# Operands, low-rank terms and bank copies moved between the products of a seven-product fp32 kernel

### What does this kernel compute?

```
# x: (8, 256, 1024) fp32; F = 2752, rank 16
gate = x @ W_gate.T + 0.5 * (x @ A_gate[id].T) @ B_gate[id].T
up   = x @ W_up.T   + 0.5 * (x @ A_up[id].T) @ B_up[id].T
act  = silu(gate) * up
x    = x + act @ W_down.T + 0.5 * (act @ A_down[id].T) @ B_down[id].T
logits = x @ Wr.T + 5 * one_hot(language)
gates  = softmax of the two largest logits, 0 elsewhere
h      = x @ A.T                      # 8 experts x rank 16
x      = x + x @ W.T + 2 * sum over experts of gates * (h @ B.T)
```

### What does the change do?

The order of the list changes in both stages: (0,3) with its term 12 goes behind (1,4), and the entries of pairs 2 and 3, TAIL, LOGITS, GATES and EXPERT move by a product or two. Each operand of x is made one product later. The low-rank weights of pairs 1 and 2 are split at the term 12 of pair 1 and at TAIL. At the start, the low-rank loads and the load of the second weight tile go ahead of part of x, and the weights of (0,5) are made before the loop. At the end of the first half, the ordering of the low-rank weights and operand 5 move behind the last bank copy.

```diff
@@ schedule
     at = products((0, 1), (0, 2), (1, 1), (1, 2), (0, 5), (1, 5), (0, 6), (1, 6), (0, 7)) + terms(0, 11, 22)
-    at += products((1, 7), (0, 4)) + terms(0, 21) + products((0, 3)) + terms(0, 12)
+    at += products((1, 7), (0, 4)) + terms(0, 21)
     if stage == GATE:
-        at += products((1, 4), (2, 1), (1, 3), (2, 2), (2, 5), (2, 6)) + terms(1, 11, 22, 21, 12)
-        at += products((3, 1)) + [("TAIL", 2, 0)] + products((2, 7), (3, 2)) + terms(2, 11, 22)
-        at += products((2, 4)) + terms(2, 21) + products((2, 3)) + terms(2, 12)
+        at += products((1, 4), (0, 3)) + terms(0, 12) + products((2, 1), (1, 3), (2, 2), (2, 5), (2, 6))
+        at += terms(1, 11, 22, 21, 12) + products((2, 7), (3, 1)) + [("TAIL", 2, 0)] + products((2, 4), (3, 2))
+        at += terms(2, 11, 22, 21) + products((2, 3)) + terms(2, 12)
     else:
-        at += terms(1, 11, 22) + products((1, 4)) + terms(1, 21) + products((2, 1)) + [("LOGITS", 1, 0)]
-        at += products((1, 3)) + terms(1, 12) + products((2, 2), (2, 5)) + [("GATES", 2, 0)] + products((2, 6), (2, 3))
-        at += [("EXPERT", 2, 0)] + products((2, 7)) + [("EXPERT", 2, 1)] + products((2, 4)) + terms(2, 11, 22, 12, 21)
-        at += products((3, 1), (3, 2))
+        at += terms(1, 11, 22) + products((1, 4)) + terms(1, 21) + products((0, 3)) + terms(0, 12)
+        at += [("LOGITS", 1, 0)] + products((2, 1))
+        at += products((1, 3)) + terms(1, 12) + products((2, 2), (2, 5)) + [("GATES", 2, 0)]
+        at += products((2, 6), (2, 3), (2, 7)) + [("EXPERT", 2, 0)] + products((2, 4)) + [("EXPERT", 2, 1)]
+        at += products((3, 1)) + terms(2, 11, 22, 12, 21) + products((3, 2))
...
-PREPARE = {(0, 1): 6, (1, 1): 7, (0, 5): 4, (0, 6): 3}
+PREPARE = {(0, 2): 6, (1, 2): 7, (1, 5): 4, (1, 6): 3}
@@ SyncE, the first loads
             load(0, 2, w_gu[0])
+            of = load_ranks(0)
             for k in range(KH):
                 load_x(0, 1, k)
-            of = load_ranks(0)
+            load(0, 3, w_gu[1])
             for k in range(KH, KT):
                 load_x(0, 1, k)
-            load(0, 3, w_gu[1])
...
@@ ScalarE, end of the first half
                             if j == 4:
                                 round_w(half + 1, GATE, *first[2])
-                                order_ranks(half + 1)
-                                round_xs(half + 1, GATE, 5)
...
                         if p == PAIRS[OUT] - 1 and half + 1 < HALVES:
                             round_w(half + 1, GATE, *first[3])
+                            order_ranks(half + 1)
+                            round_xs(half + 1, GATE, 5)
@@ VectorE, ahead of the loop
             split_w(0, GATE, *first[2])
-            x_sums(0, GATE, 5)
             split_w(0, GATE, *first[3])
+            weight_sum(0, GATE, 0, 5)
+            x_sum(0, GATE, 5, 0)
+            split_w(0, GATE, *first[WRING])
+            x_sum(0, GATE, 5, 1)
             split_xs(0, GATE, 5)
@@ VectorE, end of the first half
                             if j == 4:
-                                split_step(half + 1, GATE, 2)
-                                split_xs(half + 1, GATE, 5)
+                                split_w(half + 1, GATE, *first[2])
...
                 if half + 1 < HALVES:
-                    split_step(half + 1, GATE, 3)
+                    split_w(half + 1, GATE, *first[3])
+                    for n in (2, 3):
+                        for p, j in SUMS[GATE][n]:
+                            weight_sum(half + 1, GATE, p, j)
+                    split_xs(half + 1, GATE, 5)
```

More of the change, by code:

```diff
@@ L1010, in _ @@
             order_ranks(0)
+            round_w(0, GATE, *first[WRING])
             round_xs(0, GATE, 5)
@@ L1025, in _ @@
                             copy(buf(0, 1, 0), bank_a(0)).then_inc(a_read, 1)
-                        round_next(half, GATE, STEP[GATE][(p, j)])
+                        if half or (p, j) != first[0]:
+                            round_next(half, GATE, STEP[GATE][(p, j)])
                         if (p, j) in PREPARE:
@@ L1031, in _ @@
                             round_lb(half, 0)
[L1032 to L1035, removed]
                         elif j == 5 and p >= 3:
@@ L1042, in _ @@
                     elif kind == "TAIL":
+                        round_lb(half, 2)
                         act_tail(half)
@@ L1047, in _ @@
                     elif j == 12 and p:
+                        if p == 1:
+                            round_lb(half, 1)
                         sc.wait_ge(d_read, g + 1)
@@ L1450, in _ @@
             split_w(0, GATE, *first[2])
-            x_sums(0, GATE, 5)
             split_w(0, GATE, *first[3])
+            weight_sum(0, GATE, 0, 5)
+            x_sum(0, GATE, 5, 0)
+            split_w(0, GATE, *first[WRING])
+            x_sum(0, GATE, 5, 1)
             split_xs(0, GATE, 5)
-            for n in range(WRING):
+            for n in range(WRING + 1):
                 for p, j in SUMS[GATE][n]:
-                    weight_sum(0, GATE, p, j)
+                    if (p, j) != (0, 5):
+                        weight_sum(0, GATE, p, j)
             for half in range(HALVES):
@@ L1463, in _ @@
                                 act1(half, p - 1)
-                        split_next(half, GATE, STEP[GATE][(p, j)])
+                        if half or (p, j) != first[0]:
+                            split_next(half, GATE, STEP[GATE][(p, j)])
                         if (p, j) in PREPARE:
@@ L1469, in _ @@
                             split_lb(half, 0)
-                        elif (p, j) == (3, 1):
-                            split_lb(half, 1)
                         elif (p, j) == (2, 7):
                             act1(half, 1)
-                            split_lb(half, 2)
                         elif (p, j) == (3, 2):
@@ L1482, in _ @@
                     elif kind == "TAIL":
+                        split_lb(half, 2)
                         add_tail(half)
@@ L1494, in _ @@
                         take_d(half, GATE, p, xr[:, 6, CH:NT] if p == 0 else None)
+                        if p == 1:
+                            split_lb(half, 1)
                 nc.vector.memset(ldown, 0.0).then_inc(ldown_cleared, 1)
```

### Where does the old version spend its time?

How to read it: one execution, slowest core, us unless ns; L and a number is a source line. 1 busy time by engine, 2 the same in 40 slices (tenths; PEclk the granted TensorE clock), 3 DMA queues, 4 the chain that set the end, 5 groups by cost and what they waited for, 6 DMA issues and landing times.

```text
span 1706.6 us, 19289 instructions
## 1 busy us (share of the span) xinstructions
PE 1651.2 (97%) x7124; PEld 1344.1 (79%) x7124; DVE 1101.5 (65%) x1530; ACT 585.9 (34%) x956; POOL 96.8 (6%) x144
## 2 busy tenths in 40 slices
PE   6899999999999999999988999999999999999999
PEld 4678888888888888767876888888888888887777
DVE  7655555555576666886585655555556666668964
ACT  5533333333331111243355333333334211113432
POOL 4001000000000000000200000000000000000010
PEclk9899999999999999999998999999999999999999
DMA  5125322222252322223622352222223422233143
GB/s 189 60 94 196 110 93 104 84 84 90 84 171 86 96 90 87 84 95 133 152 57 87 100 183 84 90 83 84 90 95 123 139 86 87 87 99 115 65 118 67
DMA packets 63743, 175.83 MB, mean 103 GB/s; under 512 B 9090, under 2 KB 19586, under 8 KB 63650
## 3 DMA queue, kind: packets, MB, share of 16 engines
q1 hardware_dynamic: 49376, 133.33, 23.8%
q0 software_dynamic: 11968, 32.88, 6.9%
q10 hardware_dynamic: 2306, 8.39, 1.2%
HBM read 135.24 MB, written 42.21 MB: 104 GB/s over the span
## 4 chain that ended last, share of the span: by engine, by line
PE 88%; DVE 6%; ACT 2%; issue 2%; SPq 1%; DMA 1%; DVEq 0%; ACTq 0%
PE chain L662 31%; PE cd L662 11%; PE bc L662 11%; PE cd L776 7%; PE bc L776 7%; PE ex L776 7%; PE chain L776 7%; DVE xv_lo L1133 2%; DVE xr L1139 1%; DVE wv_lo L1133 1%; ACT xv_hi L818 1%; PE bc L676 1%; PE cd L676 1%; PE bc L742 1%; PE ex L742 1%
## 5 line engine op out<-in xcount | busy, mean ns | idle before, releaser
L662 PE MATMUL chain<-xv_hi,wv_hi 128*128 128x512 f32 x864 | 346.6, 401 | 32.2 <-ACT xb L818 12.0
L662 PE MATMUL chain<-xv_lo,wv_hi 128*128 128x512 f32 x864 | 343.7, 398 | 0.0
L662 PE MATMUL chain<-xv_hi,wv_lo 128*128 128x512 f32 x864 | 343.3, 397 | 0.0
L1133 DVE TENSOR_TENSOR wv_lo<-stage,wv_hi 128x512 fp32r<-128x512 f32 x216 | 148.5, 690 | 212.0 <-ACT wv_hi L818 212.0
L1133 DVE TENSOR_TENSOR wv_lo<-sums,wv_hi 128x512 fp32r<-128x512 f32 x162 | 112.0, 691 | 178.9 <-ACT wv_hi L818 178.9
L662 PEld LDWEIGHTS chain<-xv_hi,wv_hi 128*128 128x128 f32 x864 | 166.9, 193 | 73.1 <-ACT xb L818 15.3
L818 ACT ACTIVATE wv_hi<-stage 128x512 fp32r<-128x512 f32 x216 | 135.4, 630 | 211.2 <-PE cd L662 105.3
L818 ACT ACTIVATE xv_hi<-stage 128x1024 fp32r<-128x1024 f32 x88 | 89.1, 1052 | 328.4 <-PE cd L742 81.0
L662 PEld LDWEIGHTS chain<-xv_hi,wv_lo 128*128 128x128 f32 x864 | 166.6, 193 | 36.1
L662 PEld LDWEIGHTS chain<-xv_lo,wv_hi 128*128 128x128 f32 x864 | 167.1, 193 | 35.1
L818 ACT ACTIVATE xb<-chain 128x512 f32<-128x512 f32 x171 | 102.1, 597 | 256.2 <-PE chain L662 251.6
(11 more groups left out here) (163 smaller groups left out, 2560.5 us busy)
## 6 DMA issues: line engine op xcount, KB each, us to landing
stage<-w_gu SPq DMA_DIRECT2D x86, 512.0 KB, 4.5
stage<-w_down SPq DMA_DIRECT2D x44, 512.0 KB, 3.5
act_dram<-xb POOLq DMA_DIRECT2D x84, 256.0 KB, 2.3
stage<-act_dram SPq DMA_DIRECT2D x42, 512.0 KB, 3.5
xb<-lb_dram SPq DMA_DIRECT2D x132, 64.0 KB, 4.3
xr<-x_t SPq DMA_DIRECT2D x32, 256.0 KB, 6.8
xr<-x_t SPq DMA_DIRECT2D x16, 512.0 KB, 9.9
stage<-w_out SPq DMA_DIRECT2D x16, 512.0 KB, 4.3
```

Of the source, the lines that this page charges most:

```text
L662: mm = nc.tensor.matmul(out_bank, wv[w][:, n % WRING, k * P:(k + 1) * P], x_operand(j, a, k), start=opens and first, stop=last, skip_group ...
L1133: return nc.vector.tensor_tensor(dst, whole, high.bitcast(F32), ALU.subtract)
```

### What were the times without the change?

| | |
|---|---|
| time, median of 3 runs | 1703.66 us (1703.57 to 1707.55) |
| the profiled execution | 1708.34 us, span 1706.6 us |
| TensorE matmul busy | 1651.2 us (97%) |
| VectorE busy | 1101.5 us (65%) |
| ScalarE busy | 585.9 us (34%) |
| chain that ended last | TensorE 88%, VectorE 6%, ScalarE 2% |

### What happened to the run time?

Faster: a run takes 1.2% less time than it did.

| | before | after |
|---|---|---|
| time, median (lowest to highest) | 1704.95 us (1703.57 to 1707.55, 4 runs) | 1685.26 us (1684.72 to 1686.75, 4 runs) |
| ratio, 95% interval | | 0.9884 (0.9867 to 0.9901) |
| the profiled execution | 1708.34 us | 1685.17 us |

The change saves 19.7 us, 1.2%. The profiled execution of before stood 3.4 us above its median, so the two traces differ by a little more, 23 us.

What follows compares the result with a forecast made beforehand. TensorE, busy nearly all of the span, was taken to set the end. Gains of 16, 8, 3 and 4 us sum to 31 us of 1703.7 us; 2 us taken back for reappearing waits gives 1675 us, range 1663 to 1690 us.

Steps and rivals of the forecast that it cites:

- 8 us a half in the gate stage: Gate stage's low-rank region: 1.3 of 4.0 us wait stays, the tail's 2.6 us and most of the slow product go; 16 us in all.
- 4 us a half in the output stage: First expert term: one more product ahead removes the 2.7 us wait and the slow 4.10 us product behind; 8 us in all.
- 3 us at the start: Start: earlier splits of operand 5's first weights let products start earlier, but VectorE's sum of work stays; 3 us estimated.
- 4 of the 12.0 us of waits for bank copies: End of first half: bank copies no longer stand behind the gathering of low-rank weights; 4 us of 12.0 us come back.
- The way to a slower end: (0,3) one product ahead of (1,3), pair 0's tiles free later: 2 us wait, 5 us in each of four stages; 1715 us.

### Why was the prediction right in its range and wrong on half of its terms?

The time, 1685.3 us, lies in the range of 1663 to 1690 us, and the change is faster as forecast, by 19.7 us where 29 us were forecast. It lies there by the largest term and the width of the range: of the 31 us of gains that were added up, the 16 us of the gate stage came (18.5 us in the traces), and of the other 15 us under 5 us.

**Main cause.** The gain comes from the gate stage's low-rank region, in each half: TensorE waited there 0.8, 4.0, 2.65 and 1.27 us, and two products, (3,1) and the (2,7) behind the tail's terms, ran mostly at the lower clock, in 5.5 and 4.5 us (granted clock 0.50 from 78 to 84 us, mean 0.83 over 30 us). The new list puts the product (2,7) ahead of (3,1), which waits until VectorE has multiplied pair 1's output by its silu, and splits the tail's and pair 2's weights with products between split and use. Of the four waits 0.8 and 1.2 us are left, 1.5 to 2.1 us are new at (3,5), and the clock is 1.00. The two shorter waits of before, and all that is left after, from the waits of TensorE between 70 and 100 us (waiter and releaser: us in total, times, longest us):

```profile
PE bc L676 <- DVE lbw L1133: 1.3, 1, 1.3
PE cd L676 <- DVE lbw L1133: 0.8, 1, 0.8
```

```profile
PE bc L663 <- DVE xb L1138: 1.5, 1, 1.5
PE chain L663 <- DVE xb L1144: 1.2, 1, 1.2
PE cd L677 <- DVE lbw L1135: 0.8, 1, 0.8
```

So idle time fell from 8.7 to 3.5 us in the first half; the rest of its 9.6 us are matmuls that no longer run slow. With this list and its splits alone put into the kernel before, 13.3 us of the 19.7 us were there (1691.2 against 1704.5 us), and the first gate stage gained the same 9.6 us as in the full change. The product alone is not enough: with (2,7) alone moved the kernel took 1703.7 us against 1706.4 us, no clear gain, as TensorE then waited 3.2 and 2.8 us for the weights. What the earlier splits would give without (2,7) was not measured.

**Right: 8 us a half in the gate stage.** The forecast left 1.3 us of the 4.0 us (1.2 us measured), and took away the tail's wait and the slow product. The traces gained 9.6 and 8.9 us.

**Half right: 4 us a half in the output stage,** from one more product ahead of the first expert term. Its wait of 2.7 us and the slow product behind it are gone in both halves. The second half gained 4.3 us; the first lost 0.5 us. There the same list brings the copy of (3,1) up to the store of pair 1's output, whose buffer it takes, while eight loads of the next half's x keep the DMA engines busy (share 0.89 from 798 to 803 us, 1.08 in the 5 us behind). Two lines of the chain that ended last (start us, us, what), the store and the product behind the wait:

```profile
798.87 8.94 DMA out<-xb
...
810.98 4.56 PE bc L663 x12
```

The store lasts 8.9 us, ScalarE waits 6.8 us for it, TensorE 2.2 us at (3,5), and that product runs slow. With the loads held back the store landed after 4.2 us and the copy came at once, but ScalarE then waited 13.7 us for a weight tile queued behind them, and the kernel took 1695.7 us; so the loads delay the store, and how much of the 2.2 us is its own stays open. With the whole output list undone the kernel took 1694.5 us, 9 us more; the one trace of that shows 5.3 us, part of it elsewhere.

**Wrong: 3 us at the start.** It gained 0.2 us at the low-rank terms, less than the 1.9 us by which traces of the same start differ. The first products do start earlier ((0,5) at 21.7 us, not 25.2 us), but VectorE, whose sum of work the change leaves, fills these stretches; windows of the changed kernel, at the start and in the output stage:

```profile
20.00:42.00 22.00, 12.92 (x54) 9.45 (x52) 21.84 (x25) 11.47 (x15) 16.30 (x13) 0.94 0.28 87
...
740.00:765.00 25.00, 20.99 (x82) 16.80 (x81) 24.23 (x28) 13.94 (x19) 0.00 (x0) 0.86 0.00 1
```

VectorE is busy 21.84 of 22 us and 24.23 of 25 us. What TensorE gained early it idled away at (0,7).

**Wrong: 4 of the 12.0 us of waits for bank copies.** They grew to 17.1 us. The one at the end of the first half, the only one that stood behind the gathering of low-rank weights, did fall, from 3.0 to 0.7 us, and the product behind it from 4.5 to 3.0 us. But (0,7) waits for the copy of (0,6), and that stands on ScalarE behind the rounding of operand 4, which waits for VectorE: 2.5, 2.5, 1.5 and 2.5 us before, 5.7, 4.0, 2.6 and 4.0 us now. The forecast reckoned with what was taken from ahead of one copy, and didn't ask behind what the other copies stood, nor what each later operand would have to wait for. With the operands put back to their old places the kernel took 1681.0 us, 4.2 us less than the change: making each operand one product later is a loss here. That the order of the copy alone costs these waits, a theory made after the result, fell as well: with the copy ahead of the rounding they shrank from 17.1 to 6.1 us, yet the kernel took 1682.9 us, and its ratio to before was the change's own (0.9883 against 0.9884), since 6.0 us of wait came up at the routing's transposes instead.

The Trainium skill, "PSUM — Partial Sum Buffer", section "Engine vs sequencer instructions", calls ScalarE's and VectorE's queues strict FIFO. The trace agrees: the copy of (0,6), whose matmuls were done by 33.7 us, ran at 41.5 us, behind a rounding that wasn't ready.

**The way to a slower end didn't come.** (1,3) behind (0,3) waits 0.5 us in each gate stage, with no slow product behind it, and not 2 us in each of four stages. (Its 1715 us didn't follow from its own terms: 5 us in each of four stages, with the gains gone, make 1723.7 us.) The tiles that come free a step later cost nothing that shows in the change; they showed once the copy was out of the way, as ScalarE's 6.6 us for a tile.

### What carries over to other kernels?

Where several short waits follow one another, filling the first only moves the idle time to the next: count the slack of the whole region, and move the producers of the later ones with it. A copy that frees a bank waits for all that stands ahead of it on its engine; before an operand is made later or earlier, look for the copies behind it. And where an engine is full in a stretch (21.8 of 22 us), look there first: starting TensorE's products up to 3.5 us earlier gained 0.2 us at its end.

### What did the runs show of the hardware?

A product behind a wait of 2 us may run slow or not, in the same kernel: in the trace of the change, (3,5) took 4.6 us behind 2.17 us in the first output stage and 3.0 us behind 2.10 us in the second gate stage. At the latter place it took 3.0 us behind waits of 2.10 and 2.24 us (the change, and the change with the bank copy put ahead of operand 4's rounding), and 4.6 us behind 2.15 and 2.27 us (the kernel before with only the new gate list, and the change with the operands at their old places). The mean granted clock of the stretch was 1.00 in the first of these and 0.83 in the third:

```profile
923.00:931.00 8.00, 5.90 (x27) 4.55 (x26) 6.12 (x10) 2.94 (x6) 1.15 (x2) 1.00 0.24 67
```

```profile
925.00:935.00 10.00, 7.85 (x28) 5.98 (x27) 6.53 (x10) 3.35 (x6) 1.16 (x2) 0.83 0.19 53
```

Even a wait of 2.7 us ended both ways: ahead of the first expert term of the first half the clock behind it was 0.78 in the kernel before and 1.00 in the change with the output list undone. The Trainium skill, "TensorE: Matmul & The Clock Gate", section "What's actually happening", says of the slow matmuls at the start of one kernel that their number varies from run to run. The traces show such a spread behind later waits too, with 1.6 us at this place. A trace's gain of such a size at one wait may therefore be chance.
